# The thought stage's norm folded into its weights during the first stage, and its side work moved to other engines

**Profile.** The page is one execution under the profiler, slowest core; times in us unless marked ns, Lnnn a source line. Parts: engine busy times, 40 slices in busy tenths (PEclk is TensorE's granted clock), DMA queues, the critical chain, the costliest instruction groups (busy, mean ns, idle before and its releaser), DMA issues. The chain is left out here.

```text
span 411.8 us, 6638 instructions; the slowest of 8 cores (407.4 to 411.8 us)
## 1 busy us (share of the span) xinstructions
PE 359.0 (87%) x2298; PEld 277.4 (67%) x2298; DVE 266.7 (65%) x630; ACT 233.4 (57%) x528; POOL 184.1 (45%) x167
## 2 busy tenths in 40 slices
PE   7939877899899379686998979899999799999994
PEld 6623322388787258575877978788797599978773
DVE  1599999867543618998786788765357785423312
ACT  3896565313202067847569758877735588982221
POOL 0079999435300044693966867674214332000000
PEclk9975999999755569898999989999988989999998
DMA  7599700008910046411663942642009740000000
GB/s 170 146 270 178 264 0 0 0 19 258 321 42 3 0 103 172 114 52 51 110 137 119 175 94 89 153 104 78 2 1 300 226 107 2 1 2 2 0 0 13
DMA packets 27877, 39.90 MB, mean 97 GB/s; under 512 B 16076, under 2 KB 17900, under 8 KB 26733
## 3 DMA queue, kind: packets, MB, share of 16 engines
q1 hardware_dynamic: 27845, 39.49, 36.7%
HBM read 37.70 MB, written 0.21 MB: 92 GB/s over the span
## 5 line engine op out<-in xcount | busy, mean ns | idle before, releaser
L1910 DVE SCALAR_TENSOR_TENSOR s_acc<-psum,s_conv,s_acc 128x255 f32<-128x255 f32 (+2 forms) x96 | 38.8, 473 | 14.2 <-ACT s_acc L1724 13.9
L415 POOL TENSOR_TENSOR m_drive<-m_dtu,m_b_all 128x1024 f32<-128x1024 f32 x15 | 36.0, 2410 | 21.8 <-DVE m_dtu L658 21.8
L162 POOL TENSOR_TENSOR rstd<-rstd,root_power 128x2 f32<-128x2 f32 (+1 forms) x7 | 4.5, 639 | 89.4 <-DVE rstd L149 89.4
L540 PE MATMUL psum<-m_read,ident 128*128 128x512 f32 x64 | 35.1, 677 | 10.7 <-DVE m_read L682 10.7
L671 DVE TENSOR_TENSOR_SCAN m_state<-psum,m_drive 128x1024 f32<-128x1024 f32 x16 | 36.5, 2280 | 0.1
L606 ACT ACTIVATE psum<-m_dt,m_a 128x255 f32<-128x255 f32 x64 | 26.6, 462 | 17.4 <-DVE m_state L671 17.4
L1654 PE MATMUL psum<-s_ring_out,s_yg 128*128 128x256 f32 x128 | 32.5, 400 | 3.5 <-DVE s_yg L1965 3.5
L540 PEld LDWEIGHTS psum<-m_read,ident 128*128 128x128 f32 x64 | 11.9, 206 | 26.3 <-DVE m_read L682 16.0
L1654 PEld LDWEIGHTS psum<-s_ring_out,s_yg 128*128 128x128 f32 x128 | 24.4, 198 | 7.1 <-issue 4.1
L1572 PE MATMUL psum<-x_feat,s_ring_in 128*128 128x256 f32 x96 | 24.8, 404 | 0.0
L1861 POOL TENSOR_TENSOR s_sq_sum<-s_sq_sum,s_sq 128x512 f32<-128x512 f32 x15 | 20.8, 1388 | 7.8 <-ACT s_sq L1778 7.5
(11 more groups left out here) (391 smaller groups left out, 1087.8 us busy)
## 6 DMA issues: line engine op xcount, KB each, us to landing
s_ring_in<-in_s_w_in SPq DMA_DIRECT2D x32, 256.0 KB, 4.0
x_w_gu<-in_x_w_gu SPq DMA_DIRECT2D x1, 4224.0 KB
s_ring_out<-in_s_w_out SPq DMA_DIRECT2D x16, 256.0 KB, 4.2
x_w_dn<-in_x_w_dn SPq DMA_DIRECT2D x1, 2112.0 KB
f_d_w<-in_f_d_w SPq DMA_DIRECT2D x2, 1024.0 KB, 12.3
m_b_all<-m_bc_dram SPq DMA_DIRECT2D x4, 512.0 KB, 7.8
s_w_bc<-in_s_w_bc SPq DMA_DIRECT2D x1, 2048.0 KB, 10.7
a_w_q<-in_a_w_q SPq DMA_DIRECT2D x1, 2048.0 KB, 16.7
```

Source lines behind the costliest of these rows:

```text
L415: return eng.tensor_tensor(drive[:, n % SLOTS, :, :], dtu[:, :, :], b_all[:, n, :].unsqueeze(1).broadcast_to([P, MC, TOK]), ALU.mult)
L540: mm = pe.matmul(psum[:, Y + h, :], sh.ident[:, :], read[:, n % 2, part, :].rearrange("p m n -> p (m n)"), start=False, stop=n == MS - 1, ...
L1910: ins = v.scalar_tensor_tensor(out=dst[:, f, back:SEQ], in0=bank(b)[:, f, 0:SEQ - back], scalar=k.conv[:, row, SK - 1 - back:SK - back], i ...
```

**Starting point.**

| what | before |
|---|---|
| time, median of 3 runs | 416.09 us (413.7 to 416.37) |
| profiled execution, time / span of its slowest core | 413.78 us / 411.8 us |
| TensorE, VectorE, ScalarE, GpSimd busy | 87%, 65%, 57%, 45% of the span |
| scan of the first stage | 24.7 to 78.8 us |
| thought stage, first column sum to its last scale | 105.7 to 142.8 us |
| granted TensorE clock, 26 to 38 us / 40 to 106 us / 108 to 150 us | 0.50 / 1.00 / 0.50 |

**Task.**

```python
def layer_norm(x, gamma, beta):                  # eps 1e-6
    mu = jnp.mean(x, axis=-1, keepdims=True)
    var = jnp.mean(jnp.square(x - mu), axis=-1, keepdims=True)
    return (x - mu) * jax.lax.rsqrt(var + EPS) * gamma + beta

# the first stage: a scan over the tokens, DM = 256, inner size 512, 16 states
h = dA * h + dt_t[:, :, None] * B_t[:, None, :] * u_t[:, :, None]
y_t = jnp.einsum('bds,bs->bd', h, C_t)

# the third stage ("thought"), K_STEPS = 4, hidden size 1024
x_norm = layer_norm(x, in_gamma, in_beta)
thought = x_norm[:, -1, :] @ agg_w + agg_b
for _ in range(K_STEPS):
    t = layer_norm(thought, pn_gamma, pn_beta)
    t = jax.nn.gelu(t @ d1_w + d1_b, approximate=False)
    thought = thought + (t @ d2_w + d2_b)
broadcast = (thought @ bc_w + bc_b)[:, None, :]
gate = jax.nn.sigmoid(x @ gate_w + gate_b)
return layer_norm(x + gate * broadcast, out_gamma, out_beta)

# all six stages: x = _layernorm(x + stage(x)), in the order
# mamba scan, token experts, thought, SSD, attention, mixture of experts
```

**Patch.** Three things are done. The gamma of the step's norm is multiplied into the first weights and the row mean is taken out of the second weights, both by ScalarE in the first stage; the product of beta with the first weights, which has to read them before they are scaled, becomes eight pairs of fp32 products between the scan's sums, in states 2 to 9. GpSimd takes what it splits later and adds x and the last beta. TensorE computes the first tile of the gate ahead of the four steps, adds the biased column onto the second product in PSUM, and gathers the step means over all steps.

```diff
@@ first stage (mamba): constants and schedule @@
-        SUMS_FROM, REST_FROM, THIRD_FROM = 4, 4, 12
+        SUMS_FROM, MINUS_FROM, CENTRE_FROM = 4, 5, 6
+        BIAS_FROM, SCALE_FROM, REST_FROM = 2, 10, 12
@@ first stage, GpSimd @@
             def take_first(q):
                 w, piece = piece_at(q)
-                (sh.thought_down if q >= PARTED else sh.thought_up).wait(pool)
+                if q >= PARTED:
+                    pool.wait_ge(centred, HO // PARTED * (q - PARTED + 1))
+                else:
+                    pool.wait_ge(up_scaled, q + 1)
                 pool.tensor_tensor(w.rest[:, piece], w.raw[:, piece], upper(w.raw[:, piece]), ALU.subtract).then_inc(rest_made, 1)
...
                 drive_by(pool, n).then_inc(drive_ready, 1)
-                if REST_FROM <= n < REST_FROM + 2 * PARTED:
+                if REST_FROM <= n < REST_FROM + PARTED:
                     take_first(n - REST_FROM)
-                elif THIRD_FROM <= n < THIRD_FROM + PARTED:
-                    make_third(n - THIRD_FROM)
-            for q in range(PARTED, 2 * PARTED):
+            for q in range(PARTED):
+                take_first(PARTED + q)
+            for q in range(2 * PARTED):
                 make_third(q)
@@ first stage, TensorE, in the loop over n, after the two sums of state n @@
+                if n == BIAS_FROM:
+                    sh.thought_small.wait(pe)
+                    sh.thought_up.wait(pe)
+                if BIAS_FROM <= n < BIAS_FROM + HO:
+                    m = n - BIAS_FROM
+                    for k in range(KC):
+                        pe.matmul(th.bias_bank(psum, m), th.d1_w[:, k, m * P:(m + 1) * P], th.beta[:, k:k + 1],
+                                  start=k == 0, stop=k == KC - 1, skip_group_check=True)
+                if n == BIAS_FROM + HO:
+                    sum_over_partitions(pe, th.bias_bank(psum, HO), sh.ones, th.small[:, th.col["d2_b"]])
                 if n + 2 < MS:
                     spread_c(n + 2)
...
-            column_product(pe, triples(psum, th.BIAS, FH // P), th.d1, th.beta_parts, FH // P, KC)
-            sum_over_partitions(pe, psum[:, th.BIAS, 3 * FH // P:3 * FH // P + 1], sh.ones, th.small[:, th.col["d2_b"]]).then_inc(bias_mm, 1)
-            norm.tensor(pe, busy=(6, 8), spare=DT_IN + 1)
+            norm.tensor(pe, busy=(6, 8), spare=DECAY + 2)
@@ first stage, ScalarE, in the loop over n, after the decays of state n @@
+                if n == SCALE_FROM:
+                    act.wait_ge(c_mm, SCALE_FROM + 2)
+                if SCALE_FROM <= n < SCALE_FROM + PARTED:
+                    at = (n - SCALE_FROM) * cut
+                    k, part = at // FH, slice(at % FH, at % FH + cut)
+                    act.activation(th.d1_w[:, k, part], th.d1_w[:, k, part], ACT.Copy, scale=gamma[:, k:k + 1]).then_inc(up_scaled, 1)
                 if n == SUMS_FROM:
                     sh.thought_down.wait(act)
                 if SUMS_FROM <= n < SUMS_FROM + HO:
                     c = n - SUMS_FROM
-                    act.activation((acc, soft)[c // MC][:, c % MC, :], th.d2_w[:, c, :], ACT.Identity, accum_out=th.d2_mean[:, c:c + 1]).then_inc(sums_made, 1)
+                    act.activation((acc, soft)[c // MC][:, c % MC, :], th.d2_w[:, c, :], ACT.Identity, accum_out=d2_sum[:, c:c + 1]).then_inc(sums_made, 1)
+                if MINUS_FROM <= n < MINUS_FROM + HO:
+                    c = n - MINUS_FROM
+                    act.wait_ge(sums_made, c + 1)
+                    act.activation(th.d2_minus[:, c:c + 1], d2_sum[:, c:c + 1], ACT.Copy, scale=-1.0 / DM).then_inc(minus_made, 1)
+                if CENTRE_FROM <= n < CENTRE_FROM + HO:
+                    c = n - CENTRE_FROM
+                    act.wait_ge(minus_made, c + 1)
+                    act.activation(th.d2_w[:, c, :], th.d2_w[:, c, :], ACT.Identity, bias=th.d2_minus[:, c:c + 1]).then_inc(centred, 1)
@@ thought stage, GpSimd @@
+            def add_beta(i):
+                if i < NT:
+                    t = came.order[i]
+                    pool.wait_ge(came.normed, i + 1)
+                    pool.tensor_tensor(with_beta[:, t, :], x.tok[:, t, :], a.out_b[:, :], ALU.add).then_inc(beta_added, 1)
...
             for i in range(K_STEPS):
+                add_beta(i)
                 serve(pool, rs)
@@ thought stage, TensorE @@
+            gate_row(first)
             pe.wait_ge(came.x_feat_ready, 1)
             sums(total, last).then_inc(summed, 1)
+            gate_part(first, 0)
...
             mm.then_inc(up_mm, 1)
+            gate_part(first, 1).then_inc(gate_mm, 1)
             pe.wait_ge(thought_summed, 1)
...
                 column_product(pe, triples(psum, UP, HC), a.d1, u_parts, HC, KC).then_inc(up_mm, 1)
-                if i == 0:
-                    came.wait_feat(pe)
-                beside(2 * i)
-                add_beta(i)
+                beside(i)
+                pe.wait_ge(biased_ready, i + 1)
+                pe.matmul(psum[:, DOWN, 0:3 * KC], sh.ident[:, :], biased_parts[:, :, :].rearrange("p k three -> p (k three)"),
+                          start=True, stop=False, skip_group_check=True)
+                pe.wait_ge(hid_ready, i + 1)
+                column_product(pe, triples(psum, DOWN, KC), a.d2, hid_parts, KC, HC, onto=True).then_inc(down_mm, 1)
                 pe.wait_ge(dot_ready, i + 1)
-                sums(step_mean, dot[:, :]).then_inc(means_mm, 1)
-                pe.wait_ge(hid_ready, i + 1)
-                column_product(pe, triples(psum, DOWN, KC), a.d2, hid_parts, KC, HC).then_inc(down_mm, 1)
-                if 2 * i + 1 < NT * (KC + 1) + 1:
-                    beside(2 * i + 1)
+                mm = pe.matmul(step_mean, sh.ones[:, :], dot[:, i:i + 1], start=i == 0, stop=i == K_STEPS - 1, skip_group_check=True)
+                if i == K_STEPS - 1:
+                    mm.then_inc(means_mm, 1)
@@ thought stage, VectorE, in a step @@
                 squares()
-                link(v.tensor_tensor(u_parts[:, :, 0], cen[:, :], vec("pn_g"), ALU.mult))
                 split_column(v, link, u_parts).then_inc(u_ready, 1)
...
                 v.wait_ge(gelu_done, i + 1)
-                v.scalar_tensor_tensor(out=dots[:, :], in0=hid, scalar=1.0, in1=a.d2_mean[:, :],
-                                       op0=ALU.mult, op1=ALU.mult, accum_out=dot[:, :]).then_inc(dot_ready, 1)
                 split_column(v, link, hid_parts).then_inc(hid_ready, 1)
-                v.wait_ge(means_mm, i + 1)
-                link.mark(v.tensor_tensor(biased[:, :], biased[:, :], step_mean.broadcast_to([P, KC]), ALU.subtract))
-                link.mark(v.tensor_tensor(mean[:, :], mean[:, :], step_mean, ALU.add))
+                v.scalar_tensor_tensor(out=dots[:, :], in0=hid, scalar=1.0, in1=a.d2_minus[:, :],
+                                       op0=ALU.mult, op1=ALU.mult, accum_out=dot[:, i:i + 1]).then_inc(dot_ready, 1)
...
                 v.wait_ge(down_mm, i + 1)
-                link(v.tensor_reduce(down[:, :], triples(psum, DOWN, KC), AX.X, ALU.add))
-                link(v.tensor_tensor(cen[:, :], down[:, :], biased[:, :], ALU.add))
-            v.tensor_scalar(thought[:, :], cen[:, :], mean[:, :], None, ALU.add).then_inc(thought_ready, 1)
+                link(v.tensor_reduce(cen, triples(psum, DOWN, KC), AX.X, ALU.add))
+            v.wait_ge(means_mm, 1)
+            link(v.tensor_tensor(mean[:, :], mean[:, :], step_mean, ALU.subtract))
+            v.tensor_scalar(thought[:, :], cen, mean[:, :], None, ALU.add).then_inc(thought_ready, 1)
```

More of the change, by code:

```diff
@@ L363, in stage_mamba @@
         dt_in = sb("m_dt_in", [P, TOK])
+        d2_sum = sb("m_d2_sum", [P, FH // P])
         bc = sb("m_bc", [2 * MS, TOK])
@@ L387, in stage_mamba @@
         sh.kv_hi_made, ctx_hi_made, ctx_lo_made = (s("m_" + n) for n in ("kv_hi_made", "ctx_hi_made", "ctx_lo_made"))
-        sums_made, means_made, y_summed, a_ready, ln_ready = (s("m_" + n) for n in (
-            "sums_made", "means_made", "y_summed", "a_ready", "ln_ready"))
-        beta_split, bias_mm = s("m_beta_split"), s("m_bias_mm")
+        sums_made, minus_made, centred, y_summed, a_ready, ln_ready = (s("m_" + n) for n in (
+            "sums_made", "minus_made", "centred", "y_summed", "a_ready", "ln_ready"))
         norm = PostNorm(sh, "m", sh.all, banks=(0, 1))
@@ L396, in stage_mamba @@
         cut = th.d1.n // PARTED
+        gamma, up_scaled = th.small[:, th.col["pn_g"]], s("m_up_scaled")
         HO = FH // P
@@ L560, in _ @@
                 mm.then_inc(norm.y_ready, 1)
-            pe.wait_ge(beta_split, 1)
-            pe.wait_ge(third_made, PARTED)
-            column_product(pe, triples(psum, th.BIAS, FH // P), th.d1, th.beta_parts, FH // P, KC)
-            sum_over_partitions(pe, psum[:, th.BIAS, 3 * FH // P:3 * FH // P + 1], sh.ones, th.small[:, th.col["d2_b"]]).then_inc(bias_mm, 1)
-            norm.tensor(pe, busy=(6, 8), spare=DT_IN + 1)
+            norm.tensor(pe, busy=(6, 8), spare=DECAY + 2)
```

(87 more changed lines are left out.)

**Outcome.** Slower: a run takes 0.8% more time than it did.

The changed kernel takes 418.1 us (median of 20 runs, 415.75 to 422.1), the kernel before, run beside it, 414.94 us (20 runs, 413.18 to 416.98). The ratio is 1.008, with a 95% interval of 1.0059 to 1.0101: slower by 0.8%, 3.2 us. Runs in a slower state (the cores of one die longer at a lower granted clock, or a time over 1.5% above the fastest) are left out of every ratio and of the times given for the experiments; the 418.1 us counts one such run in, of 422.1 us, and is 418.0 us without it. The profiled execution took 418.02 us, its slowest core (core 2) 416.3 us.

What follows compares the result with a forecast made beforehand. Two serial stretches were taken to bound the kernel: VectorE's scan-and-read chain and the thought stage's chain of small operations. 416.1 + 7.5 (scan) - 4.1 (thought stage) gave about 419.5 us, range 414 to 424.

Steps and rivals of the forecast that it cites:

- ScalarE's wait stops VectorE for 6.6 us: Scan: ScalarE waits for state 11's C row after state 10's decays, so scan 11 starts near 67.6 instead of 61.02 us.
- TensorE's clock falls in the stop and costs 0.9 us more: Scan: TensorE idles some 7 us, then runs its sums on a slower clock; 0.9 us put on that.
- the scan loses 7.5 us in sum: First stage: 6.6 us lost to ScalarE's wait and 0.9 us to TensorE's slower clock.
- the thought stage wins 4.1 us: Thought stage: 4.0 us won from the queue, 0.8 from the biased column's add, 0.7 given back.
- the queue ahead of the second product: Thought stage: TensorE begins the second product once the hidden column is split; 1.0 us won per step, 4.0 over four.
- the add of the biased column: Thought stage: 0.2 us won per step for this add, 0.8 us in all.
- 0.7 given back by the early gate parts and the extra fp32 product: Thought stage: early gate parts and the extra fp32 product cost 0.7 us of what the stage wins.
- the multiply by gamma wins nothing: Thought stage: gamma's multiply wins nothing, since TensorE's sum ends later.
- GpSimd's later splits end ahead of the norm's request: GpSimd's later splits should still end before the norm asks it for its root; no cost was put on them.

Runs made afterwards that it cites:

- the four variants: Changed kernel with one alteration each: bias pairs two states earlier, 410.1 us; TensorE kept busy, 415.9; TensorE's old thought-stage order, 422.73; comparisons moved into the wait, 417.28.

**Why the prediction was right, and where its terms were off.**

The main cause of the measured 3.2 us is one wait. ScalarE must not scale the thought stage's first weights before TensorE has read them for the product with beta; that reading ends with the scan's state 9, and ScalarE's wait stands right behind the decays of state 10, when VectorE has not yet scanned state 10. So the decays of state 11, which stand behind the wait in ScalarE's program, came 6.24 us late on every core, and the scan grew by 8.1 us (48.76 to 56.85 us, median core). With the reading ended two states earlier and all work kept, the scan took 48.93 us and the kernel 410.1 us, faster than before by 1%. Against it stand 5.2 us that the thought stage wins. The forecast change of 3.4 us and the measured 3.2 are closer than the terms: the scan lost 0.6 us more than forecast, the stretch behind it 0.65 us that were not forecast, and the thought stage won 1.1 us more. That these nearly cancel is luck.

Point by point:

- That ScalarE's wait stops VectorE for 6.6 us: measured 6.24 us. The step held.
- That TensorE's clock falls in the stop and costs 0.9 us more: the clock fell, but the cost in the scan was set too low. VectorE's waits for the C row behind the stop were 1.45 us in the median core, 0 to 1.8 us over the cores, and with TensorE kept busy in the stop the clock stayed at 1.00 and they were gone on every core. How late TensorE is back at full clock makes the spread: on core 2 it was granted 0.50 up to about 82.9 us, on core 3 only up to about 74.6 us, and core 3 had no such wait. A part of it was hidden, because a TensorE in time only met VectorE's comparisons behind the scan, still under way: taken with that stretch the half clock cost nothing on two cores, 0.6 to 0.8 us on five and up to 2.0 us on one, and keeping TensorE busy made the kernel 2.1 us faster, 0.62 of it by a shorter stop. The Trainium skill (TensorE: Matmul & The Clock Gate, Loop structure matters more than you think) says of a loop with a long DMA wait between its matmuls that they run cold; here the wait was for VectorE, and the trace agrees, with 0.50 after the 6.69 us of idle time on core 2.
- That the scan loses 7.5 us in sum: measured 8.1, as the stop was 0.4 us shorter and the waits behind it 0.6 us longer than forecast, and each of these waits delays a little more than its own length.
- That the thought stage wins 4.1 us: it won 5.2, and this is the term that was mis-sized. It was made of 4.0 for the queue ahead of the second product, 0.8 for the add of the biased column, and 0.7 given back by the early gate parts and the extra fp32 product. The queue was worth 3.5: from the split column to the product the four steps of core 1 before took 2.22, 2.62, 2.82 and 2.61 us, those of core 2 after 1.84, 1.54, 1.54 and 1.85. Putting TensorE's old order back, with one fp32 product more in it than the kernel before had, cost 4.5 us. The add held, with 0.23 us per step from the product to the request for the root; 0.4 more fell away in the fourth step, where VectorE had waited for TensorE. The 0.7 was not given back. On the same two cores the opening of the stage, from its first operation to the first step's root, took 3.74 us instead of 4.19: the gate parts fit in idle time of TensorE, and its eight small fp32 products ended in 1.03 us instead of 1.28, at a clock that now fell only after them. The dot, no longer ahead of the split, gave 0.08 us per step, and reading the mean at the end of the stage took 0.3 us back.
- That the multiply by gamma wins nothing: from the new column to the request for the root the second step takes 0.89 us (130.88 to 131.77) where it took 0.92 (115.67 to 116.59). It held.
- That GpSimd's later splits end ahead of the norm's request, and so cost nothing: the first half held (93.19 us against 98.18 on core 2), the conclusion did not. GpSimd's splits, which had ended before VectorE makes its comparisons of the token ids at the end of the scan, now run beside them. Three comparisons took 3.21 us instead of 0.69 on core 3, and one took 2.25 us by itself on core 1. The stretch behind the scan grew by 0.65 us in the median core and by up to 2.0; with the comparisons moved away it was 10.7 us on every core. The prediction had no term for it. The Trainium skill (SBUF — State Buffer, Who interferes with whom) says that VectorE and GpSimd share a port pair which one instruction holds to its end, and that VectorE needs it in its two-port modes or with two SBUF inputs. The trace agrees: 1.07 us for a comparison is about the length of one split (1.02), the mask product with two SBUF inputs went from 0.75 to 1.32 us for two on core 3, and the gate's product, which reads PSUM, took 1.27 us for two, where one took 0.69 before. In which mode the comparisons ran is not shown.

Two differences are left open. The scan starts 1.1 us later in the changed kernel and 0.8 to 1.3 us later in the four variants than in the one profile of the kernel before. VectorE's and ScalarE's work there waits for the projections, and no run told apart whether the change or the spread of the first weight loads is behind it. And the stages after the thought stage took 1.1 us less, with the same code; over the cores of one execution they vary by 3 to 4 us (before 266.9 to 269.9, after 266.7 to 270.7).

**What to carry to other kernels.**

An engine that works ahead of a chain loses its lead at a wait for something that lies behind the chain's present place; cost such a wait by where the chain will be, not by the length of what follows. Here the same work with its data ready two states earlier cost the scan 0.2 us instead of 8.1. When work moves to GpSimd's spare time, ask what VectorE does at that moment from SBUF alone, and in a short serial loop look at what stands in TensorE's queue when the operand gets ready: that, more than the count of VectorE's operations, was 3.5 of 5.2 us.

**What the runs showed of the hardware.**

After the stop TensorE was granted the half clock for very different times on cores of one execution that had the same program and nearly the same idle time: by the mean clock of the windows in which it rose, it was back at full level 9.4 us after the first products on core 2 (73.43 to about 82.9 us) and 4.5 us after them on core 3 (70.08 to about 74.6 us). It made the difference between 1.8 us and none of waiting in VectorE behind the stop, and the core that waited less there lost 1.4 us again behind the scan (12.67 us instead of 11.30). And the sharing of VectorE and GpSimd is one-sided here: on core 3 each of three comparisons grew from 0.23 to 1.07 us, while eight splits of GpSimd took 8.18 us, against 8.03 with the comparisons moved away.
